# Triangular score masks written by 32-row matmuls on four row slices of TensorE

## The edit

The two diagonal blocks of one bank were masked by one matmul with the identity as weights (128 rows) and 256 streamed columns of mask. Now a bank is masked by four matmuls, one for each 32 of the 128 mask columns: weights are 32 rows of the transposed mask, streamed are 64 columns, a 32 x 32 identity twice, once for each diagonal block. They stand on the row slice on which the bank's scores are computed afterwards, and those of all banks of a step are issued in turn, slice by slice. The wait for the maxima's bank stands after all masks of the step, where it stood after those of B. The constants in SBUF are laid out anew, 1344 columns in place of 1152. The local attention's mask stays a full-array matmul.

```diff
+WIDE = GH * P
+MASKS = 2 * WIDE + 2 * SLOT + S
...
-def pe_masks_two(pe, g, two, mask):
-    for i in range(2):
-        pe.matmul(diagonal(two[:, i, 0:AW]), g.ident16[:, :], diagonal(mask[:, :]), start=True, stop=False,
-                  skip_group_check=True)
+def pe_masks(pe, g, jobs):
+    for m in range(GH):
+        for bank, rows, mask in jobs:
+            pe.matmul(diagonal(bank)[:, :, m * SLOT:(m + 1) * SLOT], mask[rows, m, :], g.eyes[rows, :, :], start=(m == 0),
+                      stop=False, skip_group_check=True)
...
             def scores(n):
-                jobs = []
+                jobs, masks = [], []
                 if pair(n):
                     b, gi, _, _ = of_pair(n)
                     two = A.fill(pe, n)
-                    pe_masks_two(pe, g, two, g.mask_causal)
+                    masks += [(two[:, i, 0:AW], rows, g.mask_causal) for i, rows in enumerate(rows_of(n))]
...
                 if pair(n - 3):
                     b, gi, _, place = of_pair(n - 3)
                     two = Bt.fill(pe, n - 3)
-                    pe_masks_two(pe, g, two, g.mask_anti)
-                    C.wait_taken(pe, ("maxima", (n - 3) // 2 * 2 + 1))
+                    masks += [(two[:, i, 0:AW], rows, g.mask_anti) for i, rows in enumerate(rows_of(n - 3))]
...
+                pe_masks(pe, g, masks)
+                if pair(n - 3):
+                    C.wait_taken(pe, ("maxima", (n - 3) // 2 * 2 + 1))
                 if jobs:
                     lasts = pe_rows(pe, jobs)
...
-        masks16 = ctx.enter_context(nc.sbuf_tensor("masks16", [P, 3, AW], BF16))
+        masks16 = ctx.enter_context(nc.sbuf_tensor("masks16", [P, MASKS], BF16))
...
+    def slices(mask):
+        rows_of_slot = mask.T.reshape(GH, SLOT, P).transpose(1, 0, 2)
+        return np.tile(rows_of_slot.reshape(SLOT, WIDE), (P // SLOT, 1))
...
+    eyes = np.tile(np.eye(SLOT), (P // SLOT, 2))
+    c["masks"] = np.concatenate([slices(causal), slices(anti), eyes, first, window], 1).astype(np.float32)
```

More of the change, by code:

```diff
@@ L1707, in scores @@
                 def scores(t):
-                    jobs, u, v = [], None, None
+                    jobs, masks, u, v = [], [], None, None
                     for use in held(rd, "A", t):
@@ L1714, in scores @@
                         y, gi = u[1] // PAIRS, (u[1] % PAIRS) // 2
-                        pe_masks_two(pe, g, two, (g.mask_causal, g.mask_anti)[y])
+                        masks += [(two[:, i, 0:AW], rows, (g.mask_causal, g.mask_anti)[y])
+                                  for i, rows in enumerate(rows_of(u[1]))]
                         jobs += [(two[:, i, :], qT[rows, y, gi, :], kT[rows, gi, :], (FORWARD, BACKWARD)[y]["parts"])
@@ L1723, in scores @@
                         y, gi = v[1] // PAIRS, (v[1] % PAIRS) // 2
-                        pe_masks_two(pe, g, two, (g.mask_anti, g.mask_causal)[y])
-                        C.wait_taken(pe, rd, ("maxima", v[1] // 2))
+                        masks += [(two[:, i, 0:AW], rows, (g.mask_anti, g.mask_causal)[y])
+                                  for i, rows in enumerate(rows_of(v[1]))]
                         jobs += [(two[:, i, :], kT[rows, gi, :], qm[rows, :], (FORWARD, BACKWARD)[y]["parts_t"])
                                  for i, rows in enumerate(rows_of(v[1]))]
+                    pe_masks(pe, g, masks)
+                    if v:
+                        C.wait_taken(pe, rd, ("maxima", v[1] // 2))
                     if jobs:
@@ L2690, in load_lists @@
         "ident": (0, [P, P]), "one_row": (0, [P, 1]), "iota": (0, [P, E]), "neg_half": (0, [P, 32]),
-        "alibi": (1, [P, NG, S]), "masks": (0, [P, 3, AW]),
+        "alibi": (1, [P, NG, S]), "masks": (0, [P, MASKS]),
         "before0": (0, [P, P]), "after0": (0, [P, P]), "eta0": (0, [P, 1]), "wv0": (0, [P, D]), "start0": (0, [P, D]),
@@ L2741, in program @@
         g.neg_half = held["neg_half"]
-        g.mask_causal, g.mask_anti, g.mask_local = masks16[:, 0, :], masks16[:, 1, :], masks16[:, 2, 0:S]
+        g.mask_causal, g.mask_anti = (masks16[:, i * WIDE:(i + 1) * WIDE].rearrange("p (m q) -> p m q", m=GH) for i in range(2))
+        g.eyes = masks16[:, 2 * WIDE:2 * WIDE + 2 * SLOT].rearrange("p (j k) -> p j k", j=2)
+        g.mask_local = masks16[:, 2 * WIDE + 2 * SLOT:MASKS]
         g.psum = ctx.enter_context(nc.psum_tensor("bank", [P, 8, 512], FP32))
@@ L2775, in program @@
         with ExitStack() as c0:
-            masks32 = c0.enter_context(nc.sbuf_tensor("masks32", [P, 3, AW], FP32))
+            masks32 = c0.enter_context(nc.sbuf_tensor("masks32", [P, MASKS], FP32))
             block = c0.enter_context(nc.Block())
@@ L2802, in _ @@
                 dve.memset(g.x_all[:, NC * B:, :], 0.0)
-                dve.tensor_copy(masks16[:, :, :], masks32[:, :, :]).then_inc(consts_ready, 1)
+                dve.tensor_copy(masks16[:, :], masks32[:, :]).then_inc(consts_ready, 1)
         if 0 in PHASES:
@@ L2882, in shape_constants @@
     anti = np.where(k >= q, 0, no)
-    zero = np.zeros((P, P))
-    full = np.full((P, P), no)
+    def slices(mask):
+        rows_of_slot = mask.T.reshape(GH, SLOT, P).transpose(1, 0, 2)
+        return np.tile(rows_of_slot.reshape(SLOT, WIDE), (P // SLOT, 1))
     r, j = p[:, None] % WINDOW, np.arange(P)[None, :]
@@ L2888, in shape_constants @@
     first = np.where((p[:, None] < WINDOW) & (j < WINDOW), no, window)
-    c["masks"] = np.stack([np.concatenate(x, 1) for x in
-                           ((causal, zero, causal), (anti, zero, anti), (first, window, zero))], 1).astype(np.float32)
+    eyes = np.tile(np.eye(SLOT), (P // SLOT, 2))
+    c["masks"] = np.concatenate([slices(causal), slices(anti), eyes, first, window], 1).astype(np.float32)
     return c
```

## What the kernel has to compute

```python
# layer 1
scores = jnp.einsum('bhqd,bhkd->bhqk', q, k) / math.sqrt(dh)
scores = scores + alibi_bias(H, L, scores.dtype)[None]      # -inf where key > query
attn = jax.nn.softmax(scores, axis=-1)
out = jnp.einsum('bhqk,bhkd->bhqd', attn, v)

# layer 2 (q, k, v, f of the layer; a second call on the flipped sequence)
scores = jnp.einsum('bqhd,bkhd->bhqk', q, k) * scale
scores = scores + gc[:, :, :, None] - gc[:, :, None, :]     # gc: running sum of f
scores = jnp.where(causal, scores, -jnp.inf)
probs = jax.nn.softmax(scores.astype(jnp.float32), axis=-1).astype(q.dtype)
```

## Where the time went without the edit

| | |
|---|---|
| time, median of 3 | 3085.78 us (3079.25 to 3086.34) |
| span of the profiled execution | 3084.0 us |
| TensorE matmul busy | 2726.9 us (88%), 25880 instructions |
| TensorE weight load busy | 2025.6 us (66%), 25880 instructions |
| VectorE busy | 2071.2 us (67%) |
| ScalarE busy | 1795.1 us (58%) |
| mask matmuls (L235) | 1536, busy 242.1 us, first at 257.2, last at 2345.0 us |
| mean granted TensorE clock | 0.939 |

### Its profile

How to read it: one execution, slowest core, us unless ns; L and a number is a source line. 1 busy time by engine, 2 the same in 40 slices (tenths; PEclk the granted TensorE clock), 3 DMA queues, 4 the chain that set the end, 5 groups by cost and what they waited for, 6 DMA issues and landing times. The chain is left out here.

```text
span 3084.0 us, 67656 instructions
## 1 busy us (share of the span) xinstructions
PE 2726.9 (88%) x25880; PEld 2025.6 (66%) x25880; DVE 2071.2 (67%) x6099; ACT 1795.1 (58%) x3611; POOL 867.2 (28%) x876
## 2 busy tenths in 40 slices
PE   6867999999589999999999999999998567999965
PEld 5755577777356666666666666666666356999943
DVE  4545544444356876677766786668765478999998
ACT  1132355555256666666666666666665368888876
POOL 2222400000212222232232322222221244333377
PEclk8767999999799999999999999999999768999987
DMA  6110144444100000000000000000000003666611
GB/s 194 28 21 21 32 134 133 138 137 143 42 10 16 12 5 16 16 16 12 5 16 16 15 10 8 16 16 12 1 12 12 6 29 99 200 202 195 192 41 45
DMA packets 104318, 175.10 MB, mean 57 GB/s; under 512 B 16416, under 2 KB 73280, under 8 KB 103872
## 3 DMA queue, kind: packets, MB, share of 16 engines
q1 hardware_dynamic: 95808, 153.98, 16.8%
q0 software_dynamic: 8192, 16.79, 1.9%
HBM read 131.00 MB, written 26.74 MB: 51 GB/s over the span
## 5 line engine op out<-in xcount | busy, mean ns | idle before, releaser
L1938 POOL TENSOR_TENSOR l_rinv<-l_ssm,w_neg_half 128x8 f32<-128x8 f32 x128 | 210.0, 1641 | 613.6 <-DVE l_ssm L2223 613.5
L247 PE MATMUL bank<-l_kT,l_qT 32*128 32x128 f32 (+1 forms) x3072 | 359.6, 352 | 1.7 <-DVE l_qm L1309 1.6
L247 PE MATMUL bank<-l_qm,l_kT 32*128 32x128 f32 (+1 forms) x3072 | 355.9, 349 | 0.8 <-DVE l_qm L2134 0.4
L1968 ACT ACTIVATE l_probsT<-bank 128x768 f32<-128x768 f32 x256 | 207.8, 812 | 203.2 <-PE bank L247 202.4
L266 DVE TENSOR_REDUCE l_tops<-bank 128x2 f32<-128x256 f32 (+1 forms) x384 | 196.5, 512 | 183.2 <-PE bank L247 180.1
L235 PE MATMUL bank<-masks,ident 128*128 128x256 bf16 x1536 | 242.1, 275 | 32.6 <-DVE l_tops L267 30.5
L247 PEld LDWEIGHTS bank<-l_kT,l_qT 32*128 32x128 f32 x3072 | 203.6, 187 | 84.6 <-issue 66.0
L2601 DVE RECIPROCAL l_rden<-l_den 128x256 f32<-128x256 f32 x128 | 224.0, 1750 | 30.8 <-ACT l_den L2528 30.3
L825 POOL DMA_INDIRECT back<-sorted_y,pos x128 | 125.5, 980 | 423.2 <-DMA sorted_y<-l_y_tile 390.1
L267 DVE TENSOR_REDUCE l_tops<-bank 128x2 f32<-128x512 f32 (+1 forms) x384 | 227.6, 593 | 0.0
L235 PEld LDWEIGHTS bank<-masks,ident 128*128 128x128 bf16 x1536 | 143.6, 98 | 120.4 <-DVE l_tops L267 86.9
(11 more groups left out here) (337 smaller groups left out, 7321.5 us busy)
## 6 DMA issues: line engine op xcount, KB each, us to landing
l_expert<-in_experts SPq DMA_DIRECT2D x72, 768.0 KB, 4.1
l_expert<-in_experts SPq DMA_DIRECT2D x72, 578.0 KB, 3.5
l_x_tile<-sorted_x SPq DMA_DIRECT2D x144, 64.0 KB, 4.1
sorted_y<-l_y_tile SPq DMA_DIRECT2D x144, 64.0 KB, 3.8
l_v_half<-l_v SPq DMA_DIRECT2D x32, 264.0 KB, 3.2
sorted_x<-x_all SPq DMA_DIRECT2D x18, 256.0 KB
l_v_half<-l_v SPq DMA_DIRECT2D x32, 132.0 KB, 3.1
l_x<-in_x SPq DMA_DIRECT2D x8, 256.0 KB, 4.1
```

The source lines that it names most:

```text
L247: lasts.append(pe.matmul(bank[:, at:at + n * P], lhs[:, c * P:(c + 1) * P], rhs[:, x0 * P:(x0 + n) * P], start=False, stop=(i == 1), skip_ ...
L1938: pool.tensor_tensor(rinv[:, i, :], ssm[:, i, :], g.neg_half[:, 0:LH], ALU.pow).then_inc(rinv_ready[l], 1)
L1968: Bt.took(act.activation(probsT[:, (j // 2) % 2, 2 * (j % 2):2 * (j % 2) + 2, :], two[:, :, 0:AW], ACT.Exp), rd, use)
```

## Expected

Taking TensorE as the bound, it set 37 us saved in full steps against 11 us given back, 26 us net, of which about 0.9, 24 us, reaches the end: 3062 us, between 3020 and 3105 us.

## On the chip

Faster: a run takes 2.3% less time than it did.

The kernel with the change takes 3013.57 us (median of 4 runs, 3005.57 to 3017.84), the one before 3082.52 us (3074.12 to 3086.34): a ratio of 0.9774, 95% interval 0.9754 to 0.9794. It is faster by about 70 us, where 3062 us was predicted and 3020 us was the lower end of the range.

The account below looks back on a forecast made before the run.

Parts of the forecast that it names:

- A round of four pairs takes 0.06 to 0.11 us, likeliest 0.08: Masks of a four-bank step: four rounds take 0.32 us against 0.43, over 333 steps 37 us saved.
- A step that masks only two banks costs 0.32 us against 0.21: Masks of a two-bank step: four rounds on two slices; over 102 steps 11 us given back.
- The move from full rows to slices costs the same gap ahead of the masks as, before, behind them: Around the masks on TensorE: today's gap after the masks later stands ahead of them, the same; no size given.
- Or else TensorE can't start pairs so fast, 0.03 us a pair: Full-step masks, 0.032 us a pair: 0.51 us, 27 us more in all, about 3113 us; slower had chance 0.24.
- The later wait for the maxima moves next to nothing: TensorE's wait for the maxima, placed later in the step: moves next to nothing, like the larger constants.
- Layer 2 passes the saved time on almost one for one, layer 1 somewhat less, 0.9 in all: Both layers, TensorE busy 385.34 of 400 us in layer 2, 332.29 of 380 in layer 1: 24 us reach the end.

## Review

### Why the prediction was wrong

The direction was right and the size was not: 24 us forecast, about 70 us measured. The main cause is that the sixteen pairs of weight load and matmul that mask four banks, 32 rows each on four row slices, take 0.12 us and not the 0.32 us forecast. They come in four rounds, a round being one pair on each slice. Two errors work against each other, the price of a round and the share of the saved time that reaches the end: with the measured rounds and the share of 0.9 that was forecast, about 98 us would have been saved and the kernel would have come to some 2985 us. That the forecast missed by no more than 48 us is in part luck.

- **A round of four pairs takes 0.06 to 0.11 us, likeliest 0.08. This step failed.** It is the mis-sized term. From the weight loads of the fp32 scores, which follow each other by 0.11 us in a slice, I took half for bf16 and added something for the columns. In the kernel after a round is 0.029 us: sixteen pairs start over 0.107 us, and with the masks written twice thirty-two start over 0.224 us. The bf16 loads last 0.093 us, half of the 0.19 us of fp32 ones as supposed, but they overlap and do not show in the round. With all sixteen pairs put on one slice they started 0.029 us apart as well, over 0.447 us. So a slice takes one pair each 0.029 us, about a quarter of the 0.109 us from one old mask of 256 columns to the next, and four slices do so together. The old masks streamed as many columns in all, 4 x 256 = 16 x 64, but one after the other: 0.11 us each. The Trainium skill, page "TensorEngine Tiling (Array Packing)", section "Instruction Overhead", says that a matmul has an overhead of about 60 cycles, as long as 60 columns; a round of 0.029 us for 64 columns, at a granted clock of 1.00 (2.4 GHz), does not contradict that, but every mask here has 64 columns, so no run shows whether fewer would be cheaper.
- **A step that masks only two banks costs 0.32 us against 0.21. Failed with it.** The four rounds on two slices take 0.13 us to the first score, so these 102 steps win too.
- **The move from full rows to slices costs the same gap ahead of the masks as, before, behind them. Right.** About 0.1 us in both: behind the same 128 x 128 fp32 matmul the first mask starts 0.205 us after it, where the full-array mask started after 0.109 us.
- **Or else TensorE can't start pairs so fast, 0.03 us a pair. Did not happen.** Pairs start every 0.007 us on average, also when there are thirty-two. The 0.03 us came from the 16 fp32 pairs of the local scores on quarters of the array. In the trace before these too start about 0.006 us apart within a round of four, and the next round comes up to 0.11 us later, so their average was no limit of the feed.
- **The later wait for the maxima moves next to nothing. Right.** With the old matmuls in the new order the kernel took 3082.3 us against 3079.9 us, within the interval of no change.
- **Layer 2 passes the saved time on almost one for one, layer 1 somewhat less, 0.9 in all. Failed, and the wrong way round for the layers.** Layer 1 passed on 37.1 of 41.2 us, layer 2 only 23.6 of 61.7 us; together 0.59. With the change in layer 1 alone the kernel was already 32 us faster, from less than a third of the steps. The forecast had taken layer 1 for the less bound one from a stretch that ran past its end; in the parts with masks TensorE had been busy 95% of layer 1 and 96% of layer 2. VectorE was busy 47% of layer 1 and 71% of layer 2. In layer 2 a faster TensorE arrives early and waits for it: the idle time rose from 67.5 to 105.6 us, 13.0 us of that at the masks, which need the banks that VectorE's maxima free, and 17.8 us at transposes and a matmul that need other results of VectorE. When VectorE took the maxima over every fourth column only, which leaves it about 135 us less to do, the change was worth 45.2 us in layer 2. The same page of the Trainium skill says under "PSUM Bottleneck" that tiling speeds up TensorE but not the engines that read PSUM, and that these may become the limit; the trace of layer 2 agrees: TensorE waited 31.5 us at the masks for the maxima to be read out of PSUM, 18.5 us before the change.

The sum by measured terms: the masks of a step with four banks cost 0.53 - 0.126 = 0.40 us less up to the scores, less the 0.1 us gap that is now ahead of them, so 333 x 0.3 = 100 us; a step with two banks 0.312 - 0.126 less the same gap, 102 x 0.09 = 9 us. The busy time of TensorE in the two layers fell by 41.2 + 61.7 = 103 us. At the measured shares of the two layers that is 61 us between the traces. The ratio says 70 us, with an interval of 63 to 76 us; the rest is of the size of the difference between executions (the part ahead of layer 1 took 260 to 275 us in any kernel).

What stays open: even with fewer maxima, 26 of 71 us saved in layer 2 did not come through. Most of the waiting that grew there was for results of VectorE other than the maxima. Moving the normed transposes and the normalisation to later places in layer 2's round made the kernel 19 us slower, and moving a sum from VectorE to GpSimd changed nothing (3011.1 us): TensorE waited 8.0 us less for the maxima and 7.4 us more for normalised rows on GpSimd's path. That speaks for several chains close to the limit in one round, but it is argued and not shown which one holds how much.

No exact version was clearly faster than the changed kernel. The one with maxima over every fourth column took 2982.0 us; it needs scores of neighbouring keys that differ little enough for the exponential, which holds for these inputs but not for any.

### What to carry to other kernels

A matmul that spreads a constant over a bank needn't use the full array: cut into 32-row pieces, each on the row slice of the bank that it serves, the same number of columns ran four times as fast (0.107 us in place of four times 0.109 us), and the order of issue mattered little (3018 us bank by bank, 3014 us slice by slice). Before counting on saved TensorE time, look not only at its busy share but at the engines that it waits for, those that free the banks of the faster instructions among them: here a layer that was 95% busy passed on 90% of the saving, and one that was 96% busy only 38%; VectorE was 47% busy in the first and 71% in the second. Two kernels that both have the suspected partner relieved (here VectorE's maxima) tell this better than one, because the relief has a value of its own.

### What the runs showed of the hardware

- Matmuls on different row slices start out of program order. With the masks issued bank by bank, a score at 1561.60 us began ahead of the last mask at 1561.61 us, as in 262 of 333 such steps, and sixteen pairs still took 0.13 us up to the scores. The Trainium skill, page "TensorE: Matmul & The Clock Gate", section "The mechanism", says that matmuls start and end strictly in order; this trace differs, at least in the starts.
- A change from matmuls on all 128 rows to bf16 ones on 32 rows cost about 0.1 us here: 0.205 us from the start of a 128 x 128 fp32 matmul to the first mask behind it, where a full-array mask followed after 0.109 us.
- bf16 weights of 32 rows and 128 columns add nothing that shows to a matmul of 64 columns: pairs on one slice follow each other by 0.029 us, although one load lasts 0.093 us.
- A sum of two 128 x 512 tiles moved from VectorE (0.68 us each) took GpSimd 1.27 us each and added 156 us to its busy time in layer 2 for 128 of them. In that kernel a VectorE normalisation of 128 x 128 elements took 1.29 us in place of 0.34 us, 14 times out of 32.
- The part ahead of the attention, which no edit touched apart from the size of the constants, took between 260 and 275 us from one profiled execution to the next.
